# The spectrum's table as the opening transfer, its second half made on VectorE, the spectrum ahead of the projections, and the biases spread by TensorE

### What is the reference?

```python
# x: (8, 256, 128), 8 heads, h = 16
q, k, v = (einsum('bld,ed->bel', x, W) + b for W, b in ((Wq, bq), (Wk, bk), (Wv, bv)))
k = irfft(rfft(ssm_k_kernel, 512) * rfft(k, 512))[..., :256] + ssm_k_D[:, None] * k
kv = k.reshape(8, 16, 8, 256).transpose(0, 2, 1, 3)[:, :, None] * v.reshape(...)[:, None]
y = irfft(rfft(kv, 512) * rfft(ssm_kernel, 512))[..., :256] + kv * D[:, None]
y = (q.reshape(...) * y).sum(axis=1).reshape(8, 128, 256).transpose(0, 2, 1)
x = layernorm(x + y @ Wo.T + bo)
h = silu(x @ w1.T * s1) * (x @ w2.T * s2)
h = gelu(gelu(h @ h1.T * sh1) @ h2.T * sh2)
out = layernorm(x + h @ w3.T * s3)
```

### What does the change do?

SyncE's first transfer is now the transform and the convolution's kernel (256 KB) and the operands of the first projections come second; before, the larger table (385 KB) was the third. The sign-changed half is a product on VectorE, and the mask is made there. TensorE does `spec` ahead of `qkv 0`, beginning with the terms that need neither the sign-changed half nor the patch with `kd`. The biases come as one row, and TensorE spreads them over the partitions by a product with a row of ones, which ScalarE copies out. Three warming products become two, and shorter. Five small transfers become one, the copy of the lags moves from ScalarE's queue to SyncE's, and two of the four weight transfers move behind the first Toeplitz transfers. The diff leaves out the new semaphores and the waits on them by name.

```diff
-    qkv 0 @0; qkv 1 @1; qkv 2 @2; qkv 3 @3; spec @4; fwd 0 0 @5; fwd 0 1 @6; qkv 4 @7; qkv 5 @0; qkv 6 @1; qkv 7
...
-    qkve 0-1; kk; qkve 2-3; mul 0 3; mul 0 1-2; mulx 0 2; mul 0 0; mulx 0 1; mulx 0 3; qkve 4-8; mulx 0 0; qkve
...
-    xrev 0-3; spe 0-3; xrev 4; k2 0; wsum 0; wround 0; wsum 1-3; wround 1-3; wflag; k2 1-2; yT 0; nrm 0; yT 1;
+    biase; xrev 0-1; spe 0-3; xrev 2-4; k2 0; wsum 0; wround 0; wsum 1-3; wround 1-3; wflag; k2 1-2; yT 0; nrm 0; yT 1;
...
-        woT = sb("woT", [P, P])
-        bo = sb("bo", [P, P])
+        small = sb("small", [P, 3 * P + 4 * KB + 4])
+        woT, bo, s3_row = (small[:, n * P:(n + 1) * P] for n in range(3))
+        scales = small[:, 3 * P:3 * P + 4 * KB].rearrange("p (n k) -> p n k", n=4)
+        s3 = small[:, 3 * P + 4 * KB:3 * P + 4 * KB + 1]
...
-        dft, dft_odd, kkT = spec[:, 0:L], spec[:, L:2 * L], spec[:, 2 * L:3 * L]
-        mask = spec[:, 3 * L:3 * L + 2]
+        dft, kkT, dft_odd = spec[:, 0:L], spec[:, L:2 * L], spec[:, 2 * L:3 * L]
+        sign, ones_row = early_consts[:, 0:L], early_consts[0:1, L:L + P]
...
+            sp.dma_start(spec[:, 0:2 * L], a["spec"]).then_inc(loaded["spec"], 16)
             for i, (lo, hi) in enumerate(XT_PIECES):
                 if i == 0:
 
                     sp.dma_start(wx[:, 0:3 * P + hi * P], a["first"]).then_inc(loaded["xT0"], 16)
                 else:
                     sp.dma_start(xT[:, lo:hi, :], a["xT"][:, lo:hi, :]).then_inc(loaded[f"xT{i}"], 16)
-                if i == 1:
-                    sp.dma_start(spec[:, 0:3 * L + 2], a["spec"]).then_inc(loaded["spec"], 16)
-                if i == 2:
+                if i == 3:
                     sp.dma_start(idft[:], a["idft"]).then_inc(loaded["idft"], 16)
-            for t, name in ((woT, "woT"), (scales, "scales"), (s3, "s3")):
-                sp.dma_start(t[:], a[name]).then_inc(loaded["small"], 16)
-            for t, name in ((bo, "bo"), (s3_row, "s3_row")):
-                sp.dma_start(t[:], a[name].partition_broadcast(P)).then_inc(loaded["small"], 16)
-            for i in range(SEGS):
+            sp.dma_start(small[:], a["small"]).then_inc(loaded["small"], 16)
+            sp.wait_ge(lags_ready, 1)
+            sp.dma_start(lags_out.ap(), lags[:]).then_inc(lags_stored, 16)
+
+            def weights(i):
                 sp.dma_start(w[:, i * SEG:(i + 1) * SEG], a["w"][:, i * SEG:(i + 1) * SEG])\
                     .then_inc(loaded[f"w{i}"], 16)
+
+            for i in range(AHEAD):
+                weights(i)
...
             sp.wait_ge(lags_stored, 16)
             for i in range(4):
                 toeplitz(i, 0)
+            for i in range(AHEAD, SEGS):
+                weights(i)
             for c in range(CHUNKS):
...
-            act.dma_start(bqkv[:], a["bqkv"].partition_broadcast(P)).then_inc(loaded["bqkv"], 16)
+            act.dma_start(bqkv[0:1, :], a["bqkv"]).then_inc(loaded["bqkv"], 16)
+            act.dma_start(kd[P - 32:, :], a["kd"]).then_inc(loaded["kd"], 16)
             act.dma_start(lags[:, P - 1:], a["lags"]).then_inc(loaded["lags"], 16)
             act.dma_start(dcol[:], a["dd"]).then_inc(loaded["lags"], 16)
-            act.dma_start(kd[P - 32:, :], a["kd"]).then_inc(loaded["kd"], 16)
...
+                elif s[0] == "biase":
+                    src = full(act, ("bias",))
+                    nc.scalar.activation(bqkv[:], src[:, 0:3 * P], ACT.Copy).then_inc(bias_ready, 1)
...
-                    if s[1] == 2:
-                        act.wait_ge(lags_ready, 1)
-                        act.dma_start(lags_out.ap(), lags[:]).then_inc(lags_stored, 16)
...
+            halves_of = sign.rearrange("p (n two) -> p n two", two=2)
+            v.memset(ones_row, 1.0).then_inc(ones_row_ready, 1)
+            v.memset(halves_of[:, :, 0], 1.0).then_inc(sign_ready, 1)
+            v.memset(halves_of[:, :, 1], -1.0).then_inc(sign_ready, 1)
+            v.memset(mask[:], 1.0).then_inc(mask_ready, 1)
+            dve.wait_ge(mask_ready, 1)
+            v.memset(mask[0:1, :], 0.0).then_inc(mask_ready, 1)
...
+                elif s[0] == "odd":
+                    dve.wait_ge(loaded["spec"], 16)
+                    dve.wait_ge(sign_ready, 2)
+                    v.tensor_tensor(dft_odd, dft, sign, ALU.mult).then_inc(odd_ready, 1)
                 elif s[0] == "qkve":
                     t = s[1]
                     if nth[s] == 1:
-                        dve.wait_ge(loaded["bqkv"], 16)
+                        dve.wait_ge(bias_ready, 1)
...
-                if s[0] == "spec":
-                    pe.wait_ge(kk_ready, 1)
+                if s[0] == "bias":
+                    pe.wait_ge(loaded["bqkv"], 16)
+                    pe.wait_ge(ones_row_ready, 1)
+                    out = into(s)
+                    nc.tensor.matmul(out[:, 0:3 * P], ones_row, bqkv[0:1, :], start=True, stop=True)\
+                        .then_inc(made["bias"], 1)
+                elif s[0] == "spec":
+                    pe.wait_ge(loaded["spec"], 16)
                     out = into(s)
 
                     for part in (0, 1):
                         f = slice(part * P, (part + 1) * P)
                         near, far = (out[:, (2 * part + n) * P:(2 * part + n + 1) * P] for n in (0, 1))
-                        nc.tensor.matmul(near, dft[:, f], kkT[:, 0:P], start=True, stop=True)
-                        nc.tensor.matmul(far, dft_odd[:, f], kkT[:, 0:P], start=True, stop=False)
-                        ins = nc.tensor.matmul(far, dft[:, f], kkT[:, P:], start=False, stop=True)
+                        nc.tensor.matmul(far, dft[:, f], kkT[:, P:], start=True, stop=False)
+                        if part == 0:
+                            pe.wait_ge(kk_ready, 1)
+                            pe.wait_ge(odd_ready, 1)
+                        nc.tensor.matmul(far, dft_odd[:, f], kkT[:, 0:P], start=False, stop=True)
+                        ins = nc.tensor.matmul(near, dft[:, f], kkT[:, 0:P], start=True, stop=True)
                     ins.then_inc(made["spec"], 1)
...
-SMALL = 5
-WARM = (512, 512, 128)
+WARM = (512, 64)
+AHEAD = 2
...
-        "bqkv": np.concatenate([i["bk"], i["bv"], i["bq"]]),
-        "spec": np.concatenate([fwd, odd, kkT, mask], axis=1),
+        "bqkv": np.concatenate([i["bk"], i["bv"], i["bq"]])[None, :],
+        "spec": np.concatenate([fwd, kkT], axis=1),
...
-        "scales": np.stack([i[f"ffn_{n}_s"].reshape(KB, P).T for n in ("w1", "w2", "h1", "h2")], axis=1),
-        "s3": i["ffn_w3_s"][:, None],
-        "s3_row": i["ffn_w3_s"],
+        "small": np.concatenate([woT, rows(i["bo"]), rows(i["ffn_w3_s"]), scales.reshape(P, 4 * KB),
+                                 i["ffn_w3_s"][:, None], np.zeros((P, 3), np.float32)], axis=1),
```

More of the change, by code:

```diff
@@ L54 @@
 PE_ORDER = """
-    qkv 0 @0; qkv 1 @1; qkv 2 @2; qkv 3 @3; spec @4; fwd 0 0 @5; fwd 0 1 @6; qkv 4 @7; qkv 5 @0; qkv 6 @1; qkv 7
+    bias @7; spec @4; qkv 0 @0; qkv 1 @1; qkv 2 @2; qkv 3 @3; fwd 0 0 @5; fwd 0 1 @6; qkv 4 @7; qkv 5 @0; qkv 6 @1; qkv 7
     @2; qkv 8 @3; qkv 9 @4; qkv 10 @6; inv 0 0 @7; inv 0 1; fwd 1 1 @0; fwd 1 0 @1; qkv 11 @2; qkv 12 @3; qkv 13
@@ L73 @@
 DVE_ORDER = """
-    qkve 0-1; kk; qkve 2-3; mul 0 3; mul 0 1-2; mulx 0 2; mul 0 0; mulx 0 1; mulx 0 3; qkve 4-8; mulx 0 0; qkve
+    kk; odd; qkve 0-3; mul 0 3; mul 0 1-2; mulx 0 2; mul 0 0; mulx 0 1; mulx 0 3; qkve 4-8; mulx 0 0; qkve
     9-10; mulx 1 1; mul 1 0; mul 1 3; mul 1 1-2; qkve 11-14; qy 0 0; xbo 1; xbo 0; mul 2 0; mul 2 3; mul 2 2; ys
@@ L172, in build @@
         kd = sb("kd", [P, P])
-        scales = sb("scales", [P, 4, KB])
-        s3 = sb("s3", [P, 1])
-        s3_row = sb("s3_row", [P, P])
         w = sb("w", [P, NW])
         eps = sb("eps", [P, 1])
+        mask = sb("mask", [P, 1])
         idft = sb("idft", [P, 2, P])
@@ L201, in build @@
         zeros = esb("zeros", [P, 64])
-        esb("pad", [P, 3 * P])
+        early_consts = esb("early_consts", [P, L + P])
         xs_b = esb("xs_b", [P, 4, CW])
@@ L244, in build @@
         loaded = {n: sem(f"loaded_{n}") for n in loads}
-        pe_kinds = ("qkv", "spec", "fwd", "inv", "head", "ytr", "wo", "wtest", "x1tr", "up", "hid", "down", "ztr",
+        pe_kinds = ("qkv", "bias", "spec", "fwd", "inv", "head", "ytr", "wo", "wtest", "x1tr", "up", "hid", "down", "ztr",
                     "hidh", "downt")
@@ L289, in build @@
         zeros_ready = sem("zeros_ready")
+        sign_ready, odd_ready = sem("sign_ready"), sem("odd_ready")
+        mask_ready = sem("mask_ready")
+        ones_row_ready, bias_ready = sem("ones_row_ready"), sem("bias_ready")
         def full(eng, s, which=0):
@@ L474, in _ @@
                     elif i == 1:
+                        act.wait_ge(mask_ready, 2)
                         nc.scalar.activation(coef[:, 1], im, ACT.Copy, scale=mask[:, 0:1]).then_inc(coef_ready, 1)
@@ L541, in _ @@
                     if nth[s] == 1:
-                        act.wait_ge(loaded["small"], 16 * SMALL)
```

(27 more changed lines are left out.)

### What does the profiler show before the change?

One profiled execution on the slowest core, in us unless ns is written; L12 is line 12 of the kernel. 1 busy time (PEld: TensorE's weight loads), 2 busy tenths in 40 slices (PEclk: granted clock), 3 DMA queues, 4 the chain that ended last, 5 costly groups with the idle time before them and its releaser, 6 DMA issues.

```text
span 171.5 us, 2546 instructions
## 1 busy us (share of the span) xinstructions
PE 164.6 (96%) x792; PEld 131.9 (77%) x792; DVE 124.8 (73%) x259; ACT 101.2 (59%) x166; POOL 78.9 (46%) x88
## 2 busy tenths in 40 slices
PE   7899998999999999999999999999999999999990
PEld 2677575657988875888888888888888888889990
DVE  0349999999999997992535989674469984431573
ACT  2260699011115319655469994777999988674361
POOL 2007699999998994990200542204007640000220
PEclk9999999999999999999999999999999999999999
DMA  4999994011000000000000000010000100000022
GB/s 122 303 297 423 301 287 135 0 24 41 0 0 4 0 0 0 2 0 4 0 0 2 0 4 0 0 61 0 4 0 2 59 4 0 0 0 4 0 69 65
DMA packets 8271, 9.51 MB, mean 55 GB/s; under 512 B 896, under 2 KB 6208, under 8 KB 8256
## 3 DMA queue, kind: packets, MB, share of 16 engines
q1 hardware_dynamic: 7968, 9.06, 16.7%
q10 hardware_dynamic: 288, 0.25, 0.5%
HBM read 8.23 MB, written 1.07 MB: 54 GB/s over the span
## 4 chain that ended last, share of the span: by engine, by line
PE 73%; DVE 8%; POOL 6%; DMA 4%; issue 3%; ACT 3%; ACTq 1%; POOLq 0%; DVEq 0%
PE psum L879 42%; PE psum L839 13%; PE psum L838 6%; POOL xs_b L428 4%; DMA kd<-in_kd 4%; PE psum L824 3%; DVE prod_a L626 2%; PE psum L811 2%; PE psum L855 2%; DVE tok L734 1%; PE psum L804 1%; POOL rstd L408 1%; DVE stats L716 1%; DVE xs_a L626 1%; PE psum L924 1%
## 5 line engine op out<-in xcount | busy, mean ns | idle before, releaser
L879 PE MATMUL psum<-hidden,wr 128*128 128x512 f32 (+1 forms) x312 | 67.6, 372 | 0.0
L879 PEld LDWEIGHTS psum<-hidden,wr 128*128 128x128 f32 x312 | 54.2, 188 | 9.7 <-POOL hidden L446 0.2
L685 DVE TENSOR_TENSOR hidden<-ring,hidden 128x512 fp32r<-128x512 f32 x36 | 27.0, 763 | 23.3 <-ACT hidden L565 23.3
L545 ACT ACTIVATE ring<-psum,scales 128x512 f32<-128x512 f32 x44 | 29.8, 687 | 18.8 <-PE psum L879 18.4
L565 ACT ACTIVATE hidden<-ring 128x512 fp32r<-128x512 f32 x44 | 26.7, 629 | 2.7 <-DVE ring L679 2.2
L440 POOL TENSOR_TENSOR kv<-tok,k 128x512 f32<-128x512 f32 x16 | 16.7, 1069 | 19.1 <-PE psum L839 16.8
L645 DVE TENSOR_REDUCE y<-qy 128x64 f32<-128x512 f32 x32 | 20.7, 670 | 0.1
L636 DVE TENSOR_TENSOR qy<-psum,tok 128x512 f32<-128x512 f32 x32 | 20.7, 673 | 0.0
L446 POOL TENSOR_TENSOR hidden<-ring,hidden 128x512 fp32r<-128x512 f32 x8 | 11.8, 1483 | 18.7 <-ACT hidden L565 18.7
L839 PE MATMUL psum<-kv,toep 128*128 128x256 f32 x64 | 19.0, 379 | 0.0
L406 POOL TENSOR_SCALAR rstd<-mv 128x4 f32<-128x4 f32 (+1 forms) x8 | 2.2, 278 | 33.8 <-DVE mv L719 27.4
(11 more groups left out here) (96 smaller groups left out, 238.5 us busy)
## 6 DMA issues: line engine op xcount, KB each, us to landing
w<-in_w SPq DMA_DIRECT2D x4, 704.0 KB, 8.8
toep<-lags_out SPq DMA_DIRECT2D x8, 256.0 KB, 5.6
tok<-in_x SPq DMA_DIRECT2D x4, 256.0 KB, 3.3
wx<-in_xT SPq DMA_DIRECT2D x3, 256.0 KB, 6.1
out_x<-tok SPq DMA_DIRECT2D x3, 256.0 KB, 2.0
spec<-in_spec SPq DMA_DIRECT2D x1, 385.0 KB, 5.9
wx<-in_first SPq DMA_DIRECT2D x1, 320.0 KB, 4.3
bqkv<-in_bqkv ACTq DMA_DIRECT2D x1, 192.0 KB, 4.4
```

The lines of the kernel that those rows point to most:

```text
L545: nc.scalar.activation(ring_of(b), src, func, scale=scale).then_inc(act_ready, 1)
L685: v.tensor_tensor(t[:, 1, b[2], :], ring_of(b), t[:, 0, b[2], :].bitcast(F32), ALU.subtract)\
L879: ins = nc.tensor.matmul(out, wt, xt, start=(i == 0), stop=(i == len(todo) - 1))
```

### How long did it take before?

| what | value |
|---|---|
| time, median of 3 runs | 172.84 us (172.57 to 173.13) |
| the profiled execution's own time | 173.3 us |
| its span | 171.5 us |
| TensorE (PE) busy | 164.6 us, 96% of the span |
| VectorE (DVE) busy | 124.8 us, 73% |
| ScalarE (ACT) busy | 101.2 us, 59% |
| GpSimd (POOL) busy | 78.9 us, 46% |
| chain that ended last, share of TensorE | 73% |
| granted TensorE clock | 1.0 of full speed |
| read from HBM | 8.23 MB |

### What did the forecast say?

Behind the opening, TensorE's fixed order was taken to bound the kernel, so a head start stays. Gains of 0.5 + 0.2 + 0.5 = 1.2 us of 172.84 gave 171.6 us, between 170.6 and 172.7.

### What happened to the run time?

Change in run time: +0.85%.

The kernel became slower. Over 17 executions of each, the median is 174.57 us after (173.33 to 176.49) and 173.09 us before (172.57 to 174.76). The ratio is 1.0085, with a 95% interval of 1.0066 to 1.0104; it leaves a few disturbed executions out, the two medians do not. The profiled execution took 174.12 us, with a span of 172.3.

A forecast was written before the change was run, and what follows sets the result against it.

The forecast's parts named there:

- the rest of the spectrum runs at 1.2 us to 6.2: TensorE's opening: after the new VectorE product and the patch, near 5.0 us, the remaining spectrum products take 1.2 us.
- four projections then take as long as before, 2.6 us: TensorE's opening, behind the spectrum: four projections take 2.6 us, to 8.8 us.
- the strongest way to the other side: Opening: clock still low during spectrum and projections, 1.3 and 2.6 us longer at worst; time 173.7 us; slower had chance 0.09.
- The arrival of the data: Opening transfers: table by 4.2 us, first operands by 5.2, new VectorE product and patch near 5.0.
- The exposed addition of biases: Before the first forward transform: last addition, about 0.6 us, no longer hides behind the spectrum; transform starts at 9.5.
- the head start: First forward transform on TensorE starts 0.5 us sooner, at 9.5 us instead of 10.02, and this stays to the end.
- VectorE's earlier start: VectorE's products with the spectrum start near 10.3 us rather than 11.81, as the coefficients are there by then.
- What the order gives back later: Behind the opening: some 0.2 us ahead of the first inverse transform, some 0.5 of TensorE's 0.70 us wait at 29.12.

### Why was the prediction wrong?

**The main cause.** The change warms TensorE for about 2 us where the kernel before did for 4.1, and follows that with a product on a single row of the array, the one that spreads the biases. The clock then rises at 9.05 us instead of 5.05. The last four of the six products of the spectrum take 0.43 us from start to start instead of 0.22, the first two are slow as well, and so is the first projection. With the identity times zeros on all 128 rows in the place of the spreading product (the biases left out) and everything else left alone, the first forward transform started 1.98 us sooner, at 9.84 instead of 11.82, the last VectorE operation 1.99 us sooner, and the time was 173.06 us, as before the change (ratio 0.9985, 0.9930 to 1.0040). And with two of the three warming products of the kernel before put on one row, and nothing else, that kernel slowed down by a ratio of 1.0105 (1.0070 to 1.0139), as its clock rose at 9.84 us. That one row is enough to delay the clock is thus shown; it is not the only thing that does. Among kernels with all products on 128 rows it also varied: with the biases on 128 rows, a pause of 0.36 us before them and the rest of the change the clock rose at 7.31 us, and with a longer second warming product in place of the pause at 5.20.

**The step that failed** is “the rest of the spectrum runs at 1.2 us to 6.2”, and with it “four projections then take as long as before, 2.6 us”. Both took durations from rows at the full rate and put them into a stretch in which the clock had not risen. The spectrum ended at 7.56 us, 1.36 us later than forecast, and the projections took 3.35 us, from 7.56 to 10.91, 0.75 us more than forecast. The 2.6 us is also not what they took before, which is 3.1 us, from 5.02 to 8.13; it is what four take at the full rate without a wait, as with the product on all rows (6.31 to 8.93). The forecast had named the late clock as the strongest way to the other side, at 173.7 us, but held it unlikely and gave slower 0.09. Its price, about 2 us, was right: the late clock cost 1.98 us at the first forward transform. Its stated reason was fewer warming products and gaps; that a product with one row would not do as warming was not seen.

The Trainium skill, “TensorE: Matmul & The Clock Gate”, section “Part 1: The HAM clock gate (the "warmup" mystery)”, says that “the default state is throttled, and activity releases the throttle”. The traces agree: the kernel before opens with passes of 512 columns that start 0.85 us apart (at 1.83, 2.69 and 3.54 us), and its forward transforms take 0.43 for such a pass (two products, four passes, 10.02 to 11.74). The same section says that the number of slow products of one kernel differs between executions; no kernel here has two traces to show it.

**The arrival of the data** was right. The table and the patch were forecast by 4.2 and 5.0 us; the patch started at 4.40 and the product for the second half ended at 5.14. The operands were forecast for 5.2, and ScalarE worked on them from 5.10.

**The exposed addition of biases** was seen and slightly undersized: 0.7 us from the last projection to the transform (8.8 to 9.5), 0.91 measured (11.82 less 10.48, less the 0.43 us of the product itself), 0.74 of them as a wait. With the clock up in time the transform started at 9.84, so that the head start would have been 0.18 us and not 0.5. Moving the spectrum ahead of the projections gave TensorE little, because the spectrum had been covering just this wait.

**VectorE's earlier start** did not come: its products waited for the transform, not for the coefficients, and began at 12.95 us. Even with the clock up in time they began at 10.97, against a forecast of 10.3.

**What the order gives back later** was right in kind and too large. The forecast had 0.2 us at the first inverse transform and 0.5 at the wait near 29 us. Measured from the first transform on, the kernel now gets to the inverse transform 0.22 us faster (6.37 instead of 6.59), and in all to the last VectorE operation 0.38 us faster (158.20 instead of 158.58). The wait of 0.70 us was still 0.62, as VectorE's chain moved with TensorE's.

**The sum** by measured terms: 1.98 us for the late clock, 0.18 less for the opening without it, 0.38 less for what follows, makes 1.42 us, which is what the last VectorE operation shows, against a forecast of 1.2 us in the other direction. As the change in its order could have brought some 0.57 us (168.60 less 168.03), half of the forecast gain was not there to be had even with a good clock. Nor did a time show the 0.57 us: the kernel with the product on all rows had a ratio of 0.9985, with an interval that includes 1.

**Left open.** In five of the nine traces of changed kernels the final wait for the last store was 3.0 to 3.4 us instead of 1.2 to 1.3, beyond all computation, in kernels both with an early and with a late clock. The one trace of the kernel before and the one of it warmed on one row do not have it. The times agree with the traces: each of the five traced executions is in the upper part of its kernel's times, each of the other four in the lower. So the executions can be counted. With the biases on 128 rows and no pause 5 of 12 took 174.21 to 175.07 us, the others 172.37 to 172.99; with the identity times zeros and one warming product 4 of 12 took 174.34 to 174.96, the others at most 173.10; of 25 of the kernel before, measured beside them, 2 took 174.71 and 174.82, the others at most 173.54. In the changed kernel itself it is 5 of 17, against 1 of 17 before. The late landing is thus more frequent in the changed kernels and costs nearly 2 us where it comes. The forecast had no term for it. The clock does not seem to bring it, as it comes with an early clock too and none of the eight executions of the kernel warmed on one row stands apart. Which part of the change does is not shown.

### What carries over to other kernels?

Before moving work into TensorE's opening, ask at which rate it will run there: take durations from rows at the same level of the clock, and price the work at double where the clock's rise is not assured. Do not let a product on one row stand in for warming. A step that seems to be only in the way may be covering another engine's last operation; moving it forward exposes that one. And look at the executions one by one, not only at the median: a few with a late last store can hide what the computation gained.

### What did the runs show of the hardware?

- TensorE can be busy with hardly a pause and still have its clock rise late: with the last 2.1 us or so of the warming on one row instead of 128, the clock rose at 9.84 us instead of 5.05.
- Products on all rows do not fix the moment either: after 4.0 us of them without a break (0.92 to 4.92) the clock rose only at 6.63 us, where nearly the same opening had it at 4.47.
- The granted clock reads 1.00 in stretches where products take 0.43 us instead of 0.22 for 128 columns, as from 5 to 10 us in the kernel after, because the trace has no record of the clock ahead of its rise. In an opening, the time from start to start is the measure.
- A pause of 0.89 us less than 2 us after the clock had risen (at 3.68 us) did not lower it again.
- The last store's landing was waited for 1.2 to 1.3 us in six of the eleven traces and 3.0 to 3.4 us in the other five, all of changed kernels.
